# Last stage of an attention and gate kernel: gate weights dequantised four units ahead, last projection unit in two halves behind the last gate unit, output weights requested earlier

### What does this kernel compute?

```python
x = hidden_states                                  # (4, 2048, 4096) float32
xn = layernorm(x)
s = latent_attention(xn, ...)                      # 32 heads, causal; out: (4, 2048, 4096)
    ...
    out = out.transpose(0, 2, 1, 3).reshape(b, s, H * DV)
    return out @ w_out                             # (4096 x 4096)
w = qweight.astype(float32) * scales + scaled_zeros    # one scale and zero for each row and 128 columns
g = silu(xn @ w.reshape(4096, 4096).T + bias)
return x + s * g
```

### What was edited?

Four things in the last stage. VectorE dequantises half block u + 4, not u + 3, behind finish_rows(u), and half block 3 ahead of finish_rows(0). The projection of unit 63, which stood between gate(58) and gate(59), now stands behind gate(63), as two groups of 32 matmuls over 256 rows each. The finish and the store of unit 63 are split in the same two halves, so that its silu comes ahead of its projection. GpSimd issues the first loads of w_out blocks 3 and up once xnT_d has landed, where it waited for xnT_e.

```diff
@@ gpsimd
             load_rows(xnT_d, 3, 16, 8)
             gp.wait_ge(pv_mm, NSLOT)
             load_rows(xnT_e, 4, 24, 8)
-            gp.wait_ge(xr_ld[4], 16)
+            gp.wait_ge(xr_ld[3], 16)
             for f in range(3, 32):
                 before = f - 3 if f < 5 else f - 2
                 gp.wait_ge(wo_used, before + 1)
@@ tensor
+            def project_half(c):
+                u = UNITS - 1
+                pe.wait_ge(y_mul, u - 5 + c)
+                for K in range(32):
+                    c0 = K * NT + 512 + 256 * c
+                    mm = pe.matmul(bank(P_BANKS[(u + c) % 6])[:, 0:256],
+                                   wo_r[output_slot(31, K // 16)][:, (K % 16) * 128:(K % 16) * 128 + 128],
+                                   oT[:, c0:c0 + 256], start=(K == 0), stop=(K == 31))
+                mm.then_inc(sp_mm, 1)
...
             for u in range(2, UNITS):
                 gate(u, 0)
                 gate(u, 1)
-                if u + AHEAD < UNITS:
+                if u + AHEAD < UNITS - 1:
                     project(u + AHEAD)
+            for c in range(2):
+                project_half(c)
@@ scalar
-            store_rows(UNITS - 1)
+            for c in range(2):
+                u = UNITS - 1
+                ac.wait_ge(y_add, UNITS + c)
+                ac.dma_start(out=part(out_own, u)[:, 256 * c:256 * c + 256],
+                             in_=x_t[u % 4][:, 256 * c:256 * c + 256]).then_inc(y_st[u % 4], 16)
             for k in range(4):
-                ac.wait_ge(y_st[k], 16 * 16)
+                ac.wait_ge(y_st[k], 16 * (17 if k == 3 else 16))
@@ vector
+            def finish_half(c):
+                u = UNITS - 1
+                cols = slice(256 * c, 256 * c + 256)
+                if c == 0:
+                    ve.wait_ge(g_silu, UNITS)
+                    ve.wait_ge(x_ld[u % 4], 16 * (u // 4 + 1))
+                ve.wait_ge(sp_mm, UNITS + c)
+                ve.tensor_tensor(g_t[u % 2][:, cols], bank(P_BANKS[(u + c) % 6])[:, 0:256], g_t[u % 2][:, cols],
+                                 ALU.mult).then_inc(y_mul, 1)
+                ve.wait_ge(y_mul, UNITS + c)
+                ve.tensor_tensor(x_t[u % 4][:, cols], g_t[u % 2][:, cols], x_t[u % 4][:, cols],
+                                 ALU.add).then_inc(y_add, 1)
...
             dequantise(2)
-            for u in range(UNITS):
+            dequantise(3)
+            for u in range(UNITS - 1):
                 finish_rows(u)
-                if u + 3 < UNITS:
-                    dequantise(u + 3)
+                if u + 4 < UNITS:
+                    dequantise(u + 4)
+            for c in range(2):
+                finish_half(c)
```

### Where does the old version spend its time?

One profiled execution on the slowest core, in us unless ns is written; L12 is line 12 of the kernel. 1 busy time (PEld: TensorE's weight loads), 2 busy tenths in 40 slices (PEclk: granted clock), 3 DMA queues, 4 the chain that ended last, 5 costly groups with the idle time before them and its releaser, 6 DMA issues.

```text
span 2160.8 us, 40379 instructions; the slowest of 8 cores (2151.4 to 2160.8 us)
## 1 busy us (share of the span) xinstructions
PE 2080.8 (96%) x14810; PEld 1201.1 (56%) x15038; DVE 1053.5 (49%) x2224; ACT 670.7 (31%) x1050; POOL 90.2 (4%) x145
## 2 busy tenths in 40 slices
PE   4899999999999999999999999999999999999998
PEld 3688444666666666666666654444444444444443
DVE  3785000466666666666666643444444333334443
ACT  2565000455555555555555530000000000000000
POOL 0000000000000000000000010000000000000000
PEclk9799999999999999999999999999999999999999
DMA  9767843589888889888888899999999999999994
GB/s 196 253 221 165 192 78 59 75 134 136 133 137 135 135 135 135 135 135 135 135 135 128 133 242 223 195 196 193 191 195 191 195 195 193 182 205 179 186 184 121
DMA packets 585886, 352.35 MB, mean 163 GB/s; under 512 B 482656, under 2 KB 517856, under 8 KB 580064
## 3 DMA queue, kind: packets, MB, share of 16 engines
q1 hardware_dynamic: 521008, 227.59, 56.0%
q0 software_dynamic: 46256, 88.61, 27.0%
q10 hardware_dynamic: 18432, 33.56, 4.7%
HBM read 284.09 MB, written 25.17 MB: 143 GB/s over the span
## 4 chain that ended last, share of the span: by engine, by line
PE 91%; DMA 4%; issue 2%; DVE 2%; ACT 1%; SPq 0%; POOL 0%; DVEq 0%; ACTq 0%; POOLq 0%
PE ps_all L1290 19%; PE ps_all L1271 18%; PE ps_all L679 8%; PE ps_all L733 7%; PE ps_all L796 6%; PE ps_all L812 6%; PE ps_all L753 5%; PE ps_all L795 5%; PE ps_all L742 5%; PE ps_all L765 4%; PE ps_ka L634 3%; PE ps_kb L636 3%; PE ps_all L862 2%; DMA xa<-x_ln 1%; DMA wg_r<-w_nat 1%
## 5 line engine op out<-in xcount | busy, mean ns | idle before, releaser
L1271 PE MATMUL ps_all<-oT,wo_r 128*128 128x512 bf16 x1819 | 407.9, 379 | 4.5 <-DMA wo_r<-wout_t 2.5
L1008 DVE TENSOR_REDUCE negm<-ps_all 128x1 f32<-128x2048 f32 (+7 forms) x256 | 347.7, 1358 | 80.4 <-PE ps_all L796 63.4
L1076 ACT ACTIVATE P<-ps_all,negm 128x2048 bf16<-128x2048 f32 (+7 forms) x256 | 312.8, 1223 | 228.6 <-DVE negm L1008 228.6
L1271 PEld LDWEIGHTS ps_all<-oT,wo_r 128*128 128x128 bf16 x1856 | 181.7, 98 | 221.6 <-issue 3.2
L1370 DVE TENSOR_TENSOR g_t<-ps_all,g_t 128x512 f32<-128x512 f32 x64 | 44.3, 692 | 522.1 <-ACT g_t L1332 522.1
L1332 ACT ACTIVATE g_t<-ps_all,bias 128x512 f32<-128x512 f32 x64 | 44.0, 687 | 797.2 <-PE ps_all L1290 757.8
L1360 DVE TENSOR_SCALAR w_nat<-q_st,scz 128x128 bf16<-128x128 int32 x1024 | 268.4, 346 | 11.2 <-PE ps_x L849 11.2
L796 PE MATMUL ps_all<-krT,qr 128*128 128x512 bf16 (+1 forms) x640 | 223.7, 358 | 3.3
L795 PE MATMUL ps_all<-kn,qn 128*128 128x512 bf16 (+1 forms) x578 | 205.3, 355 | 6.8 <-ACT P L1076 2.5
L1005 DVE TENSOR_TENSOR ps_all<-ps_all,mask_sb 128x256 f32<-128x256 f32 x256 | 110.2, 431 | 180.2 <-PE ps_all L796 177.1
L733 PE MATMUL ps_all<-c_qT,wh 128*128 128x512 bf16 x735 | 174.1, 379 | 1.7
(11 more groups left out here) (85 smaller groups left out, 1930.4 us busy)
## 6 DMA issues: line engine op xcount, KB each, us to landing
q_st<-q_t SPq DMA_DIRECT2D x62, 1024.0 KB, 8.9
xa<-x_ln SPq DMA_DIRECT2D x32, 1024.0 KB, 7.8
wo_r<-wout_t POOLq DMA_DIRECT2D x64, 512.0 KB, 9.1
wh<-wh_t POOLq DMA_DIRECT2D x32, 640.0 KB, 8.9
x_t<-x_res ACTq DMA_DIRECT2D x64, 256.0 KB, 6.3
out_own<-x_t ACTq DMA_DIRECT2D x64, 256.0 KB, 5.8
wqd_bf<-wqd_t POOLq DMA_DIRECT2D x12, 1024.0 KB, 11.0
xn_scr<-xnT_own SPq DMA_DIRECT2D x1, 8192.0 KB, 40.5
```

What stands on the lines that cost most here:

```text
L1008: ve.tensor_reduce(negm[h % 2][:, p:p + 1], ps_all[:, 512 * fb:512 * fb + 256 * (i + 1)], axis=AX.X, op=ALU.max, negate=True).then_inc(s_m ...
L1076: ac.activation(P[i][:], ps_all[:, 512 * fb:512 * fb + 256 * (i + 1)], AF.Exp, bias=negm[h % 2][:, p:p + 1], accum_out=sums[h % 2][:, p:p ...
L1271: mm = pe.matmul(bank(P_BANKS[u % 6]), wo_r[k][:, (K % 16) * 128:(K % 16) * 128 + 128], oT[:, K * NT + hf * 512:K * NT + hf * 512 + 512], ...
```

### How long did it take before?

| | |
|---|---|
| time, median of 3 (lowest to highest) | 2160.04 us (2158.33 to 2161.51) |
| profiled execution: time, span of its slowest core (core 2) | 2162.31 us, 2160.8 us |
| PE busy, share of the span | 2080.8 us, 96% |
| DVE, ACT busy | 1053.5 us, 670.7 us |
| PE busy from 1400 to 1700 us and from 1700 to 2100 us, core 2 | 298.52 of 300, 398.05 of 400 us |
| granted clock, core 2: 1400 to 2100 us; 2100 to 2140; 2140 to the end | 1.00; 1.00; 0.85 |
| DMA share and rate, core 2: 1250 to 1400 us; 1400 to 1700 | 1.10, 228 GB/s; 1.05, 194 GB/s |

### What did the forecast say?

TensorE was taken to bound the last stage, with gains only at its two ends: 4.5 + 3.9 + 1.3 = 9.7 us on core 2, less 0.7 for a remnant, giving 2151.0 us, range 2147.5 to 2155.5.

### Faster or slower?

Run time stayed within half a per cent, down by 0.32%.

The changed kernel took 2153.34 us in the median of 8 executions, the kernel before 2160.8 us beside it; the ratio is 0.9968, 95% interval 0.9958 to 0.9978, or 6.9 us less. The ratios here leave out executions in which the cores of a die ran at a lower granted clock, two of these 8 and one of the 8 beside them, so they need not equal the quotient of the medians. The slowest core's span went from 2160.8 us (core 2) to 2153.0 us (core 4).

The account below looks back on a forecast made before the run.

Parts of the forecast that it names:

- TensorE bounds the stage, and a deeper queue gains nothing in its middle: Last stage, 1400 to 2100 us: TensorE is busy without listed gaps, so more dequantised weights ahead gain nothing there.
- At the end, 3.9 us of wait and slow clock go: Gate(62): the 2.31 us wait for wg_r and slow matmuls (5.13 us for 16, against 3.54) go, 3.9 us.
- The silu off the end and narrower VectorE work: 1.3 us: Behind the last matmul: last multiply's 1.00 us delay falls to about 0.2, two VectorE operations shrink; 1.3 us together.
- At the start, both waits go, 4.5 us, with 0.7 taken off for a remnant: Stage start: waits of 2.53 us for wo_r (unit 6's projection) and 1.98 us for wg_r (gate(2)) go, less 0.7.
- The slowest core follows core 2: All cores: 0, 5 and 7 lose 6 to 9 us of the same waits, so the slowest core follows core 2's 9.7.
- The way to the other side, that xnT_e is pushed back: Gate(0): w_out loads delay xnT_e, TensorE stalls up to 14 us, slow clock follows, about 2165 us; chance of slower 0.02.

### Why was the prediction nearly right, and which term of it was too large?

The kernel went from 2160.8 to 2153.3 us, 6.9 us by the ratio; 9 us were forecast.

**Main cause.** About half of the gain, and the largest single part of it, comes from half blocks of gate weights (16 of a gate unit's 32 matmuls read one) being dequantised one gate unit sooner, at the end of the last stage: 2.7 us of waits and 0.8 us of slow matmuls, of the 7.2 us by which the stage and what follows it became shorter in the mean of the cores. In the kernel before, the last five gates run without projections between them and TensorE ran out of turned weights: 2.6 to 2.9 us of waits on every core, mean 2.7 us. Behind the longer of these waits the matmuls of four cores ran at a lower clock; on the slowest core 16 took 5.13 us instead of 3.45, with a granted clock of 0.72 from 2143 to 2149 us. In the changed kernel no core waits there and the granted clock is 1.00. With the dequantising alone put back to three units ahead, 6.0 to 7.7 us of waits stood in the last units of every core, on the slowest 3.29 and 2.82 us with 32 slow matmuls behind them, and the kernel took 1.0021 of the time of the kernel before (1.0009 to 1.0032), although it kept the rest of the change. With the last projection, its finish and its store put back instead and the dequantising kept, there was no wait in the last units, and the kernel took 0.9978 of that time, 4.8 of the 6.9 us.

**"TensorE bounds the stage, and a deeper queue gains nothing in its middle."** Nearly right. On core 2, from which the forecast was read, TensorE shows no wait between 1400 and 2100 us, and in the changed kernel no core does. But in the kernel before core 0 waited 0.3 us for weights there and core 6 0.8, which the deeper queue took away: 0.1 us in the mean of the cores.

**"At the end, 3.9 us of wait and slow clock go."** Right. From core 2 before to core 4 after, the slowest of each, the stage became 6.5 us shorter; less 1.9 at the start, that leaves 4.6. The 0.33 us wait for the last but one half block is among it, which the forecast had left out, and so are some 0.3 us of short pauses.

**"The silu off the end and narrower VectorE work: 1.3 us."** Right in kind, a little small: the stretch behind the last matmul fell from 4.9 to 3.3 us on the slowest cores. With only the last projection and its finish and store put back whole, it was 4.9 us on every core again. Moving the projection cost nothing by itself: its 64 matmuls of 256 columns took 7.15 us, as 32 of 512 columns take 7.07.

**"At the start, both waits go, 4.5 us, with 0.7 taken off for a remnant."** This is the term that was mis-sized. On the slowest cores 4.5 us became 2.6, so 1.9 us were won, and 1.2 us in the mean of the cores (2.7 to 1.6). The forecast counted two waits as two separate gains, had half block 3 turned some 10 us sooner, and took the time that a transpose needs from issue to landing as given, at most 10.4 us on core 2 before. That time grew to 21.9 us for half block 2 and 15.3 for half block 3, as they now stand beside the four early w_out loads, 4 MB of float32, on DMA engines that were already full (246 GB/s before and 247 after in this stretch). Half block 3 was begun on VectorE 24 us sooner, but its transpose went out only 6.4 us sooner, behind that of half block 2 on the queue, and landed 1.5 us sooner. So the wait for wo_r became a wait for wg_r. Three measurements bear this out. With the w_out loads late again, the waits at the start came to 1.5 and, in a second execution, 1.7 us, about the same as with the whole change (1.6 both times), as half block 3 now took 19.3 to 21.8 us from issue to landing; and the median times on one chip agreed within 1 us, 2154.2 and 2153.7: the earlier loads are worth nothing that the profiles show. With only the dequantising put back, they came to 2.2 us, so what was won at the start came mostly with the earlier half block 3. With the two less urgent of the four w_out loads held back for some 20 us, the waits fell to 0.3 us: half blocks 2 and 3 landed in at most 15.4 us on every core, and a later transpose, beside the loads then let go, took 22.6 to 25.1 us, which made TensorE wait on three cores only.

**"The slowest core follows core 2."** The stage and the stretch behind it became 7.2 us shorter in the mean of the cores (5.4 + 1.8), 8.2 us between the slowest core before and the slowest after. The slowest core after entered the stage 0.4 us later (1304.0 against 1303.6), which makes the 7.8 us between the two profiled spans. The ratio of many executions gives 6.9, nearer the mean. The forecast had read cores 0, 5 and 7 as ending within 2 us of core 2; by the spans they ended 3.2, 2.7 and 5.0 us below it. It did no harm, as every core lost the waits at its end.

**The way to the other side, that xnT_e is pushed back,** did not happen: no core waited for it. The early loads struck the transposes instead.

Of the 5.4 us that the stage lost in the mean of the cores, 1.2 are waits at the start, 2.7 waits at the end, 0.1 waits in between, and 1.0 slow matmuls: behind a wait at the end on cores 1, 2, 5 and 6 and behind one at the start on core 6, 1.5 to 1.7 us each. The other 0.4 are pauses too short to be listed as waits, and what ended them is open. What the stages took in the executions without a profile is not known, and it stays open what the earlier w_out loads are worth below some 1.5 us: over two chips the medians with and without them were 2153.3 and 2154.8 us, while the stage took the same in the profiles.

### What carries over to other kernels?

Where the bounding engine waits twice in one stretch, and both waits are for transfers through DMA engines that are already full, do not add the two up as gains: in this kernel an earlier issue moved bytes ahead of others, and what stood there before came later. Ask too what stands ahead of a transfer on its own queue: half block 3 was ready 24 us sooner and landed 1.5 us sooner. Ask of each load that is issued sooner which reader needs it first, and let only the urgent ones go early. Where a pipeline's last units lack a part of their work, check the depth of its feed by their shorter period: a queue that is deep enough for 13.8 us units ran dry at 6.9.

### What did the runs show of the hardware?

- A wait of TensorE was often, not always, followed by a stretch at the lower clock, and its length did not tell which. In the last units of the kernel before the clock fell behind waits of 2.32, 2.31, 2.23 and 2.60 us (cores 1, 2, 5, 6) and stayed behind 2.62, 2.30, 2.65 and 2.49 us (cores 0, 3, 4, 7), where eight matmuls took 1.73 us. It stayed even behind 3.54 us, on core 1 of the kernel with the dequantising put back. Behind 2.31 us, 16 matmuls of 512 columns took 5.13 us; behind 2.82 us, 5.00; behind 3.29 us, 6.25, at a granted clock of 0.60 from the end of the wait to 2128 us; but behind the 2.53 us for wo_r at the start of the kernel before, 15 recorded matmuls took 3.61 us, full speed. In the slowest stretch one group of eight matmuls began 3.37 us ahead of the next, 421 ns for each, the 1.2 GHz level; at 2.4 GHz they stand 216 ns apart (eight in 1.73 us). The Trainium skill, page "TensorE: Matmul & The Clock Gate", section "Wait — 56ns, not 53.3ns?", states 426.7 and 215.7 ns for 512 columns at the two levels. The trace agrees within 1.4%.
- A crowded DMA transpose also held its issuing queue: with the early w_out loads the two transposes stood 10.65 and 13.24 us on SyncE's queue (4.97 us at most in the same stretch before), and the loads of integers behind them went out that much later. VectorE then waited 11.07 us for half block 4, with the finish of unit 1 behind it: its multiply ended at 1334.09, and the projection that needs it began at 1334.49, so this was hidden by 0.4 us.
- Halving the last store hardly shortened it: from the end of the last add to the end of the span 2.45 us with 256 KB, 2.22 with 128 KB. The Trainium skill, page "DMA: Bandwidth & Descriptors", section "Anatomy of one DMA — SWDGE (gpsimd) path", puts the fixed part of a DMA at about 2.0 us for transfers issued by GpSimd; these stores are issued by ScalarE, and their trace shows a like amount.
